# The prologue of a fused attention and MLP layer, reordered: loads, TensorE's first work, and the first score tiles

**Trace summary.** One profiled execution on the slowest core, in us unless ns is written; L12 is line 12 of the kernel. 1 busy time (PEld: TensorE's weight loads), 2 busy tenths in 40 slices (PEclk: granted clock), 3 DMA queues, 4 the chain that ended last, 5 costly groups with the idle time before them and its releaser, 6 DMA issues.

```text
span 345.0 us, 6144 instructions; the slowest of 8 cores (338.2 to 345.0 us)
## 1 busy us (share of the span) xinstructions
PE 324.4 (94%) x2006; PEld 202.8 (59%) x2006; DVE 276.6 (80%) x512; ACT 253.6 (74%) x396; POOL 162.7 (47%) x368
## 2 busy tenths in 40 slices
PE   0699989999999999999999999999999999999896
PEld 0466868656665566666655655655566564544562
DVE  1765686999898988988999999999998996565732
ACT  1143498978879888788888798889988887641682
POOL 2690500563683674445765646634443535552300
PEclk9999699999999999999999999999999999998999
DMA  6966760406008271160242803406231040000023
GB/s 174 303 228 142 177 141 5 92 2 139 16 4 188 58 159 40 33 153 18 46 105 51 182 18 79 105 20 152 48 77 30 4 94 16 7 11 11 3 74 110
DMA packets 14096, 28.59 MB, mean 83 GB/s; under 512 B 4176, under 2 KB 8944, under 8 KB 13936
## 3 DMA queue, kind: packets, MB, share of 16 engines
q1 hardware_dynamic: 13776, 27.68, 32.5%
q10 hardware_dynamic: 288, 0.52, 0.7%
HBM read 6.08 MB, written 1.57 MB: 22 GB/s over the span
## 4 chain that ended last, share of the span: by engine, by line
PE 84%; DVE 6%; ACT 4%; DMA 3%; issue 3%; POOL 0%; SPq 0%; DVEq 0%; POOLq 0%
PE ps L909 17%; PE ps L956 14%; PE ps L928 12%; PE ps L890 11%; PE ps L824 6%; PE ps L832 4%; PE ps L758 4%; DVE attn L1182 3%; DMA y<-x 3%; PE ps L857 2%; ACT neg_s L683 2%; PE ps L1015 2%; DVE neg_s L1171 2%; PE ps L1027 2%; PE ps L1041 2%
## 5 line engine op out<-in xcount | busy, mean ns | idle before, releaser
L683 ACT ACTIVATE neg_s<-neg_s,neg_max 128x1024 f32<-128x1024 f32 x96 | 110.6, 1152 | 36.8 <-DVE neg_s L1171 36.2
L1171 DVE TENSOR_SCALAR_CACHE_REDUCE neg_s<-ps 128x1024 f32<-128x1024 f32 x96 | 116.7, 1219 | 20.3 <-PE ps L890 18.5
L1182 DVE CUSTOM_DVE_ANT_0 attn<-ps,attn 128x1024 f32<-128x1024 f32 x96 | 116.9, 1218 | 11.6 <-ACT attn L667 8.2
L667 ACT ACTIVATE attn<-ps 128x1024 f32<-128x1024 f32 x96 | 97.2, 1012 | 8.8 <-PE ps L909 8.1
L532 POOL TENSOR_TENSOR crec<-csum,minus_one 128x1 f32<-128x1 f32 x96 | 52.6, 548 | 81.4 <-DVE csum L1182 81.3
L928 PE MATMUL ps<-gb_st,ga_st 96*128 96x512 f32 x192 | 71.3, 452 | 1.6 <-DVE csum L1182 1.5
L909 PE MATMUL ps<-q_st,k_st 98*128 98x512 f32 x192 | 70.4, 448 | 0.1
L956 PE MATMUL ps<-attn,vc 128*32 128x256 f32 x768 | 61.1, 391 | 0.2 <-POOL vc L541 0.2
L890 PE MATMUL ps<-k_st,q_st 96*128 96x512 f32 x186 | 60.8, 408 | 0.1
L909 PEld LDWEIGHTS ps<-q_st,k_st 98*128 98x128 f32 x192 | 28.5, 188 | 39.6 <-issue 27.2
L890 PEld LDWEIGHTS ps<-k_st,q_st 96*128 96x128 f32 x186 | 34.9, 192 | 8.4 <-DVE neg_s L1171 0.6
(11 more groups left out here) (116 smaller groups left out, 349.1 us busy)
## 6 DMA issues: line engine op xcount, KB each, us to landing
q_st<-q_hi SPq DMA_DIRECT2D x24, 128.0 KB, 2.3
k_st<-k_hi SPq DMA_DIRECT2D x24, 128.0 KB, 2.4
ga_st<-g_hi SPq DMA_DIRECT2D x24, 128.0 KB, 2.3
gb_st<-g_hi SPq DMA_DIRECT2D x24, 128.0 KB, 2.3
y<-x SPq DMA_DIRECT2D x4, 384.0 KB, 9.8
q_st<-q_lo SPq DMA_DIRECT2D x12, 128.0 KB, 2.3
k_st<-k_lo SPq DMA_DIRECT2D x12, 128.0 KB, 2.4
ga_st<-g_lo SPq DMA_DIRECT2D x12, 128.0 KB, 2.3
```

The costliest lines, as they stand in the source:

```text
L667: act.activation(attn[:, j % RING, :], wide(st_bank(j)), ACT.Exp).then_inc(st_exp, 1)
L683: act.activation(neg_s[:, s % COPIES, :], neg_s[:, s % COPIES, :], ACT.Exp, bias=neg_max[:, s:s + 1], scale=-1.0, accum_out=row_sum[:, s:s ...
L1171: dve.tensor_scalar(neg_s[:, s % COPIES, :], wide(s_bank(s)), -1.0, 3.4e38, ALU.mult, ALU.min, accum_out=neg_max[:, s:s + 1]).then_inc(s_m ...
L1182: dve.tensor_tensor_reduce(a, wide(gg_bank(j)), a, 1.0, 1e-8, ALU.mult, ALU.add, csum[:, j:j + 1]).then_inc(a_ok, 1)
```

**Starting point.**

| what | value |
|---|---|
| median of 3 runs | 346.42 us (346.29 to 346.98) |
| the profiled execution | 346.81 us |
| its span on the slowest core (core 0) | 345.0 us |
| spans of the eight cores | 345.0, 338.2, 343.2, 339.7, 342.0, 339.9, 343.5, 343.2 us |
| mean granted TensorE clock of each core | 0.985, 1.000, 0.985, 1.000, 0.985, 1.000, 0.990, 0.990 |
| busy share of the span on core 0 | TensorE 94%, VectorE 80%, ScalarE 74%, GpSimd 47% |
| TensorE on the chain that ended last | 84% of the span |

**Computes.**

```python
n = layernorm(x)                                        # over channels
q, k, v = split(n @ W_qkv)                              # 12 heads of 32
attn = softmax(q @ k.T * 32 ** -0.5)                    # 1024 x 1024 for each head
gw = softmax(q @ gp.T / softplus(t))                    # 1024 x 20 for each head
attn = attn * (gw @ gw.T)
attn = attn / (attn.sum(axis=queries) + 1e-08)
x = x + concat_heads(attn @ v) @ W_proj
x = x + gelu(layernorm(x) @ kron(c_fc_1, c_fc_2).T) @ kron(c_proj_1, c_proj_2).T
```

**Patch.** x comes in eight single tiles, from two queues (SyncE and ScalarE), and the q and k weights of group 0 are issued between them; all other weights are issued once the last x tiles are in. TensorE multiplies the identity by itself ahead of the first three transposes. The second halves of q and k of group 0 get banks of their own, and the order is q0, k0, k1, then q1 between the halves of the first direct scores. All three direct score tiles stand ahead of the first logits. The group weights of group 0 are split by GpSimd, as those of the later groups were before, one step later than before. The rows of ones come by DMA, and the rest of the first MLP weight's split stands ahead of the pipeline.

```diff
+WARM = (12, 4, 6)
+QK0 = (("q", 0), ("k", 0), ("k", 1), ("q", 1))
+def qk0_count(what, half):
+    return QK0.index((what, half)) + 1
+def qk0_bank(what, half):
+    return 6 * half + (what == "k")
+def xt_bank(t):
+    return t if t < 6 else t - 4
...
-    ("v", 0, 0, over(0, 3)), ("g", 0, 0, (3,)), ("g", 0, 1, (4,)), ("v", 0, 1, over(5, 3)),
+    ("v", 0, 0, over(0, 3)), ("g", 0, 0, (4,)), ("g", 0, 1, (5,)), ("v", 0, 1, over(6, 2)),
...
-GW_EXP, GW_SUM, GW_NORM = (0, 20, 58), (1, 21, 59), (2, 22, 60)
+GW_EXP, GW_SUM, GW_NORM = (1, 20, 58), (2, 21, 59), (3, 22, 60)
...
-    return (S_BANK, ST_BANK, GG_BANK)[s % 3] if s < FILL else S_BANK
+    return (S_BANK, GG_BANK, ST_BANK)[s % 3] if s < FILL else S_BANK
...
-    return [(what, g, piece) for what in "qkg" for g in range(1, GROUPS) for piece in range(PIECES)
-            if split_step(what, g, piece) == step]
+    return [(what, g, piece) for what in "qkg" for g in range(GROUPS) for piece in range(PIECES)
+            if (g > 0 or what == "g") and split_step(what, g, piece) == step]
...
         def _(sp):
-            for i in range(TT // 2):
-                sp.dma_start(y[:, 2 * i:2 * i + 2, 0:DIM],
-                             x_t[2 * i:2 * i + 2].rearrange("t p c -> p t c")).then_inc(x_loaded[i], 16)
-            sp.dma_start(tpar[:, 0:1], t_param).then_inc(t_in, 16)
+            for t in range(0, TT, 2):
+                sp.dma_start(y[:, t, 0:DIM], x_t[t]).then_inc(x_loaded[t], 16)
+            sp.wait_ge(const_ok, 2)
+            sp.dma_start(k_st[SPLIT:AUG, :, :].bitcast(F32), ones[:, :]).then_inc(ones_ok, 16)
+            for t in (TT - 2, TT - 1):
+                sp.wait_ge(x_loaded[t], 16)
+            sp.dma_start(wqkv[:, 0, 2, :, :], w_qkv[:, 0, 2, :, :]).then_inc(v_in, 16)
             sp.dma_start(fc1_raw, fc1).then_inc(fc1_in, 16)
-            sp.dma_start(wqkv[:, 0, 2, :, :], w_qkv[:, 0, 2, :, :]).then_inc(qkv_in, 16)
...
-                if hd < HG:
-                    wait_taken(sp, "g", 0, 1)
-                else:
-                    sp.wait_ge(g_split, hd // HG)
+                sp.wait_ge(g_split, hd // HG + 1)
...
-            sp.wait_ge(qk0_hi, 2 * NC - 1)
+            sp.wait_ge(qk0_hi, qk0_count("k", 1))
+            stack_k(0, (0, 2))
+            sp.wait_ge(qk0_lo, qk0_count("k", 1))
+            stack_k(0, (1,))
+            sp.wait_ge(qk0_hi, qk0_count("q", 1))
             stack_q(0, (0, 1))
-            sp.wait_ge(qk0_lo, 2 * NC - 1)
+            sp.wait_ge(qk0_lo, qk0_count("q", 1))
             stack_q(0, (2,))
-            sp.wait_ge(qk0_hi, 2 * NC)
-            stack_k(0, (0, 2))
-            sp.wait_ge(qk0_lo, 2 * NC)
-            stack_k(0, (1,))
...
-                jobs.append((max(split_step("g", g, PIECES - 1) + 1.5 if g > 0 else side_done("g", g, 1) + 1.5,
+                jobs.append((max(split_step("g", g, PIECES - 1) + 1.5,
...
         def _(act):
+            for t in (1, 3):
+                act.dma_start(y[:, t, 0:DIM], x_t[t]).then_inc(x_loaded[t], 16)
             act.dma_start(wqkv[:, 0, 0:2, :, :], w_qkv[:, 0, 0:2, :, :]).then_inc(qk0_in, 16)
+            for t in (5, 7):
+                act.dma_start(y[:, t, 0:DIM], x_t[t]).then_inc(x_loaded[t], 16)
...
-            for t in range(TT):
-                take_x(t)
...
+            for t in range(TT - 2):
+                take_x(t)
+            take_qk0("q", 0)
+            take_x(TT - 2)
+            take_qk0("k", 0)
+            take_x(TT - 1)
+            take_q0_whole(0)
+            take_qk0("k", 1)
+            take_qk0("q", 1)
+            take_q0_whole(1)
...
-            for t in range(3):
-                transpose_x(t)
-            for first, n, tiles in ((0, 0, (3,)), (0, 1, (4,)), (2, 0, (5, 6)), (2, 1, (7,))):
-                qk0(n, first, 2)
-                for t in tiles:
-                    transpose_x(t)
-            for n in range(NC, 2 * NC):
-                qk0(n, TT // 2, TT // 2)
+            def keep_awake(n):
+                for _ in range(n):
+                    pe.matmul(ps[:, TT - 1, 0:P], ident[:, :], ident[:, :], start=True, stop=True)
+            for t, n in enumerate(WARM):
+                keep_awake(n)
+                transpose_x(t)
+            qk0("q", 0)
+            qk0("k", 0)
+            transpose_x(3)
+            transpose_x(4)
+            qk0("q", 2)
+            transpose_x(5)
+            qk0("k", 2)
+            transpose_x(6)
+            transpose_x(7)
+            qk0("k", 4)
+            qk0("k", 6)
...
             direct_scores(0, 0)
-            direct_scores(2, 0)
+            qk0("q", 4)
+            direct_scores(0, 1).then_inc(s_mm, 1)
+            qk0("q", 6)
+            for s in (1, 2):
+                direct_scores(s, 0)
+                direct_scores(s, 1).then_inc(s_mm, 1)
             pe.wait_ge(gp_in, 16)
-            pe.wait_ge(q0_whole, NC)
             for part in range(NC):
-                pe.wait_ge(xt_ok, LOGIT_BANKS[part] + 1)
+                pe.wait_ge(q0_whole, part + 1)
+                pe.wait_ge(qk0_lo, len(QK0) - 1 + part)
                 logits(0, part, LOGIT_BANKS[part]).then_inc(logit0_mm, 1)
-                if part == 0:
-                    direct_scores(0, 1).then_inc(s_mm, 1)
...
             for t in range(TT):
-                if t % 2 == 0:
-                    dve.wait_ge(x_loaded[t // 2], 16)
+                dve.wait_ge(x_loaded[t], 16)
...
-            take_logits0(0)
...
-                if s == 0:
-                    take_logits0(1)
+                if s < NC:
+                    take_logits0(s)
```

More of the change, by code:

```diff
@@ L202, in metaformer_layer @@
         y_stats_s = sb("y_stats_s", [P, TT, 8])
+        ones = sb("ones", [P, (AUG - SPLIT) * HG * TOK // P])
         y_var, y_rstd = sb("y_var", [P, TT]), sb("y_rstd", [P, TT])
@@ L252, in wide @@
             return ps[:, bank:bank + NC, :].rearrange("p a n -> p (a n)")
-        x_loaded = [sem(f"x_loaded{i}") for i in range(TT // 2)]
-        qk0_in, qkv_in, gp_in, weights_in, t_in = sem("qk0_in"), sem("qkv_in"), sem("gp_in"), sem("weights_in"), sem("t_in")
+        x_loaded = [sem(f"x_loaded{i}") for i in range(TT)]
+        qk0_in, qkv_in, v_in, fc1_in = sem("qk0_in"), sem("qkv_in"), sem("v_in"), sem("fc1_in")
+        gp_in, weights_in, t_in = sem("gp_in"), sem("weights_in"), sem("t_in")
         last_attn = [sem(f"last_attn{c}") for c in range(AV_PARTS)]
-        fc1_in, last_in, centred_ok, x_part_ok, x_part_step = (
-            sem("fc1_in"), sem("last_in"), sem("centred_ok"), sem("x_part_ok"), sem("x_part_step"))
-        ident_ok, const_ok = sem("ident_ok"), sem("const_ok")
+        last_in, centred_ok, x_part_ok, x_part_step = (
+            sem("last_in"), sem("centred_ok"), sem("x_part_ok"), sem("x_part_step"))
+        ident_ok, const_ok, ones_ok = sem("ident_ok"), sem("const_ok"), sem("ones_ok")
         t_neg, t_exp, t_act, t_dve, fc1_ok = sem("t_neg"), sem("t_exp"), sem("t_act"), sem("t_dve"), sem("fc1_ok")
@@ L265, in metaformer_layer @@
         qk0_mm, qk0_hi, qk0_lo, q0_whole = sem("qk0_mm"), sem("qk0_hi"), sem("qk0_lo"), sem("q0_whole")
-        logit0_mm, logit0_ok, g0_hi = sem("logit0_mm"), sem("logit0_ok"), sem("g0_hi")
+        logit0_mm, logit0_ok = sem("logit0_mm"), sem("logit0_ok")
         side_mm, side_free, alt_free = sem("side_mm"), sem("side_free"), sem("alt_free")
@@ L433, in _ @@
             pool.memset(gw[:, :, :], 0.0).then_inc(const_ok, 1)
+            pool.memset(ones[:, :], 1.0).then_inc(const_ok, 1)
             for t in range(TT):
@@ L441, in _ @@
                                    ALU.pow).then_inc(x_rstd_ok, 1)
-            pool.wait_ge(x_rstd_ok, TT)
-            pool.memset(k_st[SPLIT:AUG, :, :].bitcast(F32), 1.0).then_inc(const_ok, 1)
-            pool.wait_ge(const_ok, 2)
             pool.wait_ge(fc1_in, 16)
@@ L457, in _ @@
             rest_of_fc1(1)
-            pool.wait_ge(fc1_ok, 2)
+            rest_of_fc1(3)
+            pool.wait_ge(fc1_ok, 3)
             splits = [0]
@@ L547, in _ @@
                                        grec[:, :].unsqueeze(2).broadcast_to([P, NT, GP_NUM]), ALU.mult).then_inc(g_ok, 1)
[L548 to L552, removed]
                 if 0 <= s - X_PART_AT < TT * X_PART_STEPS:
@@ L576, in _ @@
         def _(act):
+            for t in (1, 3):
+                act.dma_start(y[:, t, 0:DIM], x_t[t]).then_inc(x_loaded[t], 16)
             act.dma_start(wqkv[:, 0, 0:2, :, :], w_qkv[:, 0, 0:2, :, :]).then_inc(qk0_in, 16)
+            for t in (5, 7):
+                act.dma_start(y[:, t, 0:DIM], x_t[t]).then_inc(x_loaded[t], 16)
+            act.dma_start(tpar[:, 0:1], t_param).then_inc(t_in, 16)
             act.dma_start(gpb[:, :, :], gp_blocks).then_inc(gp_in, 16)
@@ L583, in take_x, with take_qk0 @@
                 act.copy(xn_t[:, :, t * P:(t + 1) * P],
[L584 to L591, removed]
+                         ps[:, xt_bank(t), 0:DIM].rearrange("p (k n) -> p k n", k=KC)).then_inc(xt_ok, 1)
+            def take_qk0(what, part):
```

(94 more changed lines are left out.)

**Effect.** Faster: a run takes 1.2% less time than it did.

The changed kernel takes 341.35 us (median of four runs, 340.97 to 344.71) against 346.38 us for the kernel before in the same comparison: ratio 0.9877, 95% interval 0.9829 to 0.9926, faster by 5.0 us between the medians and by 4.3 us by the ratio. The profiled execution, the fastest of the four, took 340.97 us.

A forecast was written before the change was run, and what follows sets the result against it. The prediction took the start, which nothing in the pipeline overlaps, to bound the kernel where the change acts. Its sum was 346.4 - 7 (start to tile 3) - 2 (clock dip) + 1 (group weights' stacks), about 338.0 us, between 333.5 and 342.0.

The forecast's parts named there:

- Single tiles on two queues bring the first work forward by 4 us: At the x load: single tiles on two queues, most weights held back, bring tile 2 in at 6 to 7 us.
- VectorE on tile 0 at 25 us and on tile 3 at 32, 7 us earlier: First score tiles: VectorE reaches them at about 25 and 32 us, not 32.4 and 39.2; 7 us, including the start's 4.
- the half of the q work that was to leave the path: Before the first scores: half of the 5.4 us of TensorE's last q and k work leaves the path.
- The dip of the clock weakens, 2 us: Core 0 at 34.5 to 44 us, granted clock 0.64: if the dip weakens on some cores, 2 us are won.
- The group weights' stacks, 1 us against it: In the fill: these stacks are issued behind GpSimd's split and the row-sum load, costing 1 us.
- The way to slower, weights in front of the first stacks: Held weights fill the DMA queues before the first q and k stacks; tile 3 waits, near 349 us; slower had chance 0.05.

**Why the direction was right and the sum too large.**

The kernel won 5 us because its slowest core, which sets the time, starts 4.1 us earlier and loses 1.9 us less to the low TensorE clock; the forecast, some 8 us, had counted on more from the first score tiles than they gave. The early loads are needed for it: with the loads of before put back into the changed kernel it took 346.9 to 347.8 us, no gain at all. By themselves they are not enough: put into the kernel before, they took 0.4% off. The table cuts the slowest core's time at the first transpose of x, at the first direct score (the first three score tiles are made directly from the parts of q and k, without waiting for the DMA copies that stack those parts) and at score tile 13, where the pipeline is full and behind which the slowest core of both kernels needs 286.8 us.

| term, slowest core | before (us) | changed (us) | difference |
|---|---|---|---|
| first transpose of x | 11.49 | 7.35 | -4.1 |
| from there to the first direct score | 17.19 | 13.37 | -3.8 |
| from there to tile 13 at full clock (mean of the cores that kept it) | 26.33 | 30.49 | +4.2 |
| what the low clock adds on this core | 3.16 | 1.23 | -1.9 |

The second and third row belong together: 3.0 us of q work moved from one to the other. On the cores that kept the clock the two come to 42.65 us before and 43.84 in the changed kernel, 1.2 us more. The slowest core of the kernel before took 0.9 us more than those cores ahead of its first direct score, where more of its first matmuls ran at half rate.

That the low clock is worth this much in the kernel before is shown: with its three direct score tiles contracted over 128 rows instead of 32 and nothing else changed, no core fell below 1.00 in that stretch, and it took 341.95 us instead of 346.74 (ratio 0.9863, 0.9847 to 0.9879), with the same late loads. From the first direct score to tile 13 its cores took 25.7 us, where those that fell took 29.5 and those that did not 26.3: 3.2 us for the clock and 0.6 for a shorter path. Another 1 us of the 4.8 lies ahead of that, where the edit does nothing.

- *Single tiles on two queues bring the first work forward by 4 us.* Right on the slowest core; 3.1 us on the mean of the eight. In three variants of the changed kernel with the same loads the first transpose came at 7.8 to 8.1 us on average instead of 7.3, so some of it is how the loads fell in this execution. But this alone wins little: the new loads put into the kernel before moved the first transpose by 2.5 us on average and the time by 0.4%. There, on the slowest core, a later x tile held the third tile's transposes to 10.8 us and the first q and k matmuls ran at half rate, so that 2.2 of 4.1 us were left at the first direct score. On the fastest core the last tile's normalization, 3.76 us beside GpSimd's fill of the rows of ones, and a stack that landed after 6.3 us came onto the path instead. The change avoids the long normalization by letting a DMA write the ones (it then took 0.48 us). The Trainium skill, page SBUF — State Buffer, section SBUF: two separate sides, says that VectorE, in the modes that use two of its ports, and GpSimd share a port pair as an exclusive lock: whichever instruction starts first holds it throughout, and the other is blocked. The 3.75 us beside the 3.51 us fill agree with a lock; the order does not, since the normalization starts 0.02 us ahead of the fill, and in which mode it ran no run here shows.
- *VectorE on tile 0 at 25 us and on tile 3 at 32, 7 us earlier.* This step failed, in size: tile 0 came at 26.8 us and tile 3 at 36.2, only 3.0 us earlier. Ahead of tile 0 the half of the q work that was to leave the path stayed on VectorE's: it makes the low part of that half first, as the prediction itself had said, and waited 4.1 us for it, until 26.2 us, while the scores of tile 0 were done at 24.1. From tile 0 to tile 3 the forecast had 7 us, about as before (6.8), and it took 9.4. There the prediction named the logits, but gave their new order no price: VectorE took the first of them ahead of tile 0 before, and now waits for them behind it, 2.4 us, or 1.5 at full clock, because TensorE makes them behind all three direct tiles. With the logits made between these tiles, in VectorE's own order, tile 3 came 1.6 us sooner after the first transpose at full clock. The identity products are not the loss. Without them the q and k matmuls began 0.7 us sooner after the first transpose, but the first twelve took 3.3 to 4.8 us instead of 2.75.
- *The dip of the clock weakens, 2 us.* Right in sign and size, 1.9 us on the slowest core of the profiled executions, but by luck: I had no reason for it but the spread of the spans. It was not that fewer cores fell: five before, six after. On three of the six the low clock lasted 3.4 us and cost nothing that shows at tile 13; on the slowest it lasted 6.8 us, as long as in the kernel before. But it lies earlier, from about 28 to 35 us instead of 35 to 41, and TensorE has slack there: at full clock it is busy for 13.75 of the 16 us from 28 to 44, in the kernel before for 15.52. That the slack is the reason was not tested. Nor is the smaller loss secure: one of the four runs took 344.71 us, its slowest core at 342.9.
- *The group weights' stacks, 1 us against it.* Right in its mechanism, but not paid by the slowest core. SyncE now issues these stacks behind the load of the row sums, on core 6 of the changed kernel from 47.1 us on; on core 1 of the kernel before they went out ahead of it, from 40.9. On the five cores where the clock fell briefly or not at all the chain of waits goes through the last of them. On core 6 TensorE waited 0.7 us for it, and tile 14 came 3.5 us after tile 13 instead of 2.6. The slowest core, whose low clock had made it later, lost 0.1.
- *The way to slower, weights in front of the first stacks.* Real, but small in the changed kernel: its slowest k stack took 5.6 to 7.0 us to land on the eight cores, against 3.1 to 3.8 before, yet TensorE waited for a first q stack only on the two cores that kept the clock, 0.7 and 0.4 us. With its direct scores contracted over 128 rows it waited up to 4.4 us, and the kernel took 344.38 us.

So the forecast of 338.0 took 7 us at tile 3 where 3.0 came. From tile 3 to tile 13 the slowest core then won another 2.7 us (18.98 to 16.25), for which the forecast had counted 2, and the 1 us for the stacks was not paid there. With these sizes its sum reads 346.4 - 3.0 - 2.7 = 340.7 us; 341.35 was measured.

**What to carry to other kernels.**

When cores that do the same work end several microseconds apart, cut their timelines at a few common marks before judging a change: the time is set by the slowest core's own coincidence, here the latest load and a low-clock stretch on the same core. Read the chain of waits on that core; on a faster one other links can stand on it. An early start is worth only what the next links can follow, so look for what ends the wait once the old one is gone: the later x tiles, the stacks behind the weights, the order in which a second engine takes its work. And try the one-line cause, as on the clock, before rebuilding the stage.

**What the runs showed of the hardware.**

- TensorE's granted clock fell to 0.50, the 1.2 GHz level, in the midst of work: TensorE was busy for all 16.00 us between 28 and 44 us on core 0 of the kernel before. What it had been doing was direct scores on 32 rows and logits. With the direct scores on 128 rows all eight cores kept 1.00. The Trainium skill, page TensorE: Matmul & The Clock Gate, Part 1: The HAM clock gate, knows two levels for this gate, 1.2 and 2.4 GHz; the 2 us windows inside the low stretches read 0.50 and those outside 1.00, which agrees.
- With 128 rows in three kernels, five of 24 cores fell. These five had waited 1.9 to 4.4 us for a stack of q or k before they fell or as they did; the nineteen others waited 1.5 us at most. The rows are thus not the whole cause, and no run took the wait away by itself.
- Why with 32 rows one core falls and another does not stays open. In the kernel before, the five cores that fell are those whose first six q and k matmuls took 2.85 us; on the three others they took 2.24 to 2.57. With 128 rows this does not hold: a core at 2.10 us fell and three at 2.85 did not.
- The granted clock reads 1.00 also at the start, where matmuls took about twice their time: in the kernel before the first six q and k matmuls took 2.85 us on core 0, later ones of the same shape 1.46. There the durations tell the rate, not the clock column.
- What a low stretch costs depends on where it lies: 6.8 us at the low clock cost 3.2 us of 29.5 from the first direct score to tile 13 on each of the five cores of the kernel before that fell, and 1.2 us of 31.7 on the slowest core of the changed kernel.
- A copy of 128 KB for a stack landed in 2.4 us at the median in the kernel before. It took 6.3 and 7.4 us in stretches in which the DMA engines were busy throughout (shares of 1.02 and 1.05), with the new loads in the kernel before and in the changed kernel with 128 rows.
